# Two steps of a fused two-layer kernel multiplied as plain float32 instead of as split halves

**Profiler page.** How to read it: one execution, slowest core, us unless ns; L and a number is a source line. 1 busy time by engine, 2 the same in 40 slices (tenths; PEclk the granted TensorE clock), 3 DMA queues, 4 the chain that set the end, 5 groups by cost and what they waited for, 6 DMA issues and landing times.

```text
span 313.6 us, 4611 instructions
## 1 busy us (share of the span) xinstructions
PE 293.8 (94%) x1415; PEld 247.0 (79%) x1415; DVE 252.5 (81%) x421; ACT 176.1 (56%) x297; POOL 112.1 (36%) x103
## 2 busy tenths in 40 slices
PE   1395989999999999999999999999999999999996
PEld 1294878788888778888888888888888888888885
DVE  6899999999999999999996956928838649559341
ACT  3898999999899798586143413413505323234100
POOL 0899989799699957332000000000000000000000
PEclk9999799999999999999999999999999999999999
DMA  6964210111114000053028091370560640821202
GB/s 189 364 209 179 70 34 13 57 34 33 33 37 167 1 2 0 0 153 117 0 76 262 1 306 29 88 247 0 141 193 0 200 134 0 289 45 51 85 33 101
DMA packets 13476, 31.17 MB, mean 99 GB/s; under 512 B 2323, under 2 KB 7955, under 8 KB 12435
## 3 DMA queue, kind: packets, MB, share of 16 engines
q1 hardware_dynamic: 13458, 30.98, 31.6%
HBM read 22.58 MB, written 8.39 MB: 99 GB/s over the span
## 4 chain that ended last, share of the span: by engine, by line
PE 64%; DVE 15%; POOL 8%; issue 6%; ACT 5%; DMA 1%; DVEq 0%; SPq 0%; POOLq 0%; ACTq 0%
PE acc L1501 11%; PE acc L1500 11%; PE acc L1499 11%; DVE q_ps L1028 9%; PE q_ps L1499 5%; PE q_ps L1500 5%; PE q_ps L1501 5%; PE ps_u L1486 5%; PE acc L1380 5%; ACT mask L682 3%; PE acc L1388 2%; PE acc L1505 2%; POOL weff_lo L557 2%; POOL norm L530 2%; DVE q_ps L1023 1%
## 5 line engine op out<-in xcount | busy, mean ns | idle before, releaser
L1028 DVE SCALAR_TENSOR_TENSOR q_ps<-mask,dcb,q_ps 128x512 f32<-128x512 uint8 x96 | 71.7, 747 | 2.4 <-ACT mask L682 0.8
L682 ACT ACTIVATE mask<-norm,negbrk 128x512 uint8<-128x512 f32 x96 | 62.9, 718 | 1.2 <-DVE norm L1001 1.1
L1380 PE MATMUL acc<-w_hi,weff_hi 128*128 128x512 f32 x96 | 38.1, 397 | 1.0 <-ACT b_raw L698 0.6
L1380 PE MATMUL acc<-w_lo,weff_hi 128*128 128x512 f32 x96 | 37.5, 391 | 0.0
L1388 PE MATMUL acc<-w_hi,weff_lo 128*128 128x512 f32 x128 | 32.1, 393 | 0.0
L863 ACT ACTIVATE p_hl<-ps_u 128x256 fp32r<-128x256 f32 x8 | 3.1, 382 | 44.2 <-PE ps_u L1486 44.2
L557 POOL TENSOR_TENSOR weff_lo<-quan,weff_hi 128x256 fp32r<-128x256 f32 x32 | 24.1, 770 | 9.8 <-ACT weff_hi L691 9.6
L829 ACT ACTIVATE s_hi<-s_whole 128x1024 fp32r<-128x1024 f32 x8 | 8.5, 1064 | 32.8 <-DVE s_whole L1145 32.8
L1388 PEld LDWEIGHTS acc<-w_hi,weff_lo 128*128 128x128 f32 x128 | 23.2, 188 | 4.7 <-POOL weff_lo L557 0.4
L1499 PE MATMUL acc<-t_hi,s_hi 128*128 128x512 f32 x64 | 24.9, 389 | 0.0
L1500 PE MATMUL acc<-t_lo,s_hi 128*128 128x512 f32 x64 | 24.9, 389 | 0.0
(11 more groups left out here) (181 smaller groups left out, 819.2 us busy)
## 6 DMA issues: line engine op xcount, KB each, us to landing
x_raw<-xT SPq DMA_DIRECT2D x8, 1024.0 KB, 5.8
y_out<-y SPq DMA_DIRECT2D x14, 512.0 KB, 2.9
stage<-w SPq DMA_DIRECT2D x8, 512.0 KB, 6.0
b_raw<-lora_b SPq DMA_DIRECT2D x64, 64.0 KB, 3.7
wraw<-weight SPq DMA_DIRECT2D x14, 256.0 KB, 3.0
y_out<-y SPq DMA_DIRECT2D x3, 256.0 KB, 2.0
stage<-weight SPq DMA_DIRECT2D x2, 256.0 KB, 6.1
stage<-lora_a SPq DMA_DIRECT2D x8, 64.0 KB, 2.9
```

Source lines behind the costliest of these rows:

```text
L682: a.activation(mask[:, k % 2, i, :], norm[:, k % NN, :], ACT.Sign, bias=negbrk[:, i + 1:i + 2]).then_inc(mask_ready, 1)
L1028: v.scalar_tensor_tensor(out=bank, in0=mask[:, k % 2, n - 1, :], scalar=dcb[:, n:n + 1], in1=bank, op0=ALU.mult, op1=ALU.add).then_inc(sel ...
L1380: t_.matmul(acc[2 * i + h][:], weff_hi[:, k % 3, t, i * P:(i + 1) * P], w[:, j * OP + t, h * HB:(h + 1) * HB], start=j == 0 and n == 0 and ...
```

**Timings so far.**

| | before |
|---|---|
| time, median of 3 runs | 315.91 us (315.7 to 316.06) |
| profiled execution | 315.45 us, span 313.6 us |
| TensorE matmul busy | 293.8 us (94%), 1415 matmuls |
| VectorE busy | 252.5 us (81%) |
| ScalarE busy | 176.1 us (56%) |
| GpSimd busy | 112.1 us (36%), all in the first half |
| granted TensorE clock, mean | 0.995 |

**Reference program.**

```python
def L0(x, weight, scale_log, codebook, lora_A, lora_B):
    lora_delta = lora_B @ lora_A * 0.5
    cb = codebook / max(abs(codebook))            # 8 entries
    scale = exp(scale_log)                        # one per row and group of 128
    normalized = (weight + lora_delta) / scale
    thresholds = (cb[:-1] + cb[1:]) * 0.5
    w = (cb[searchsorted(thresholds, normalized)] - normalized) + normalized
    return x @ (w * scale + lora_delta).T         # w_eff, 1024 x 1024
def L1(x, ids, W, lora_A, lora_B):
    return x @ W + (x @ lora_A[ids]) @ lora_B[ids]
x = x + L0(x)                                     # 8 x 256 x 1024
return x + L1(x)
```

**Modification.** Steps 0 and 1 multiply `quan` with the loaded W tiles (identity added) as plain float32, one matmul in place of three, and their part of U likewise from an unsplit copy of A1 that ScalarE rearranges. Their `weff_hi` and `weff_lo` are no longer made. W's tiles 0 to 3 are split last, after tiles 4 to 7 and A1. W4 and W5 are loaded before A1. VectorE's passes for steps 1 to 4 and the programs of ScalarE and GpSimd are reordered; ScalarE takes a finished quarter of M after the next high half; steps 8 and 12 are also folded (GpSimd adds the norm to the delta, in place of a VectorE pass). Fifteen filling matmuls are left of eighteen.

```diff
...
@@ -256,8 +258,10 @@
         B0, A0, A1 = [("b0", 0), ("b0", 1), ("b0", 2)], [("a0", 0), ("a0", 1)], ("a1", 0)
         W = [("w", t) for t in range(DT)]
         SLOT = {"b0": 0, "a0": 1, "a1": 2, "w": 3}
-        SPLITS = [B0[0], A0[0], B0[1], B0[2], W[0], W[1], A0[1], A1, W[2], W[3], W[4], W[5], W[6], W[7]]
-        BY_POOL = [B0[1], B0[2], W[0], W[1], A0[1], W[2], W[3], A1, W[4], W[5], W[6], W[7]]
+        WHOLE = 2
+        SPLITS = [B0[0], A0[0], B0[1], B0[2], A0[1], W[4], W[5], W[6], A1, W[7], W[0], W[1], W[2], W[3]]
+        BY_POOL = [B0[1], B0[2], A0[1], W[4], W[5], W[6], A1, W[7], W[0], W[1], W[2], W[3]]
         BY_VECTOR = [B0[0], A0[0]]
         LAST = STEPS - 1
@@ -317,7 +321,7 @@
-        FOLDED = (7, 9, 10, 11, 13, 14, 15)
+        FOLDED = tuple(range(7, STEPS))
         def subtracted(k):
             return sum(1 if i in FOLDED else 2 for i in range(k)) + 1
...
@@ -425,10 +429,12 @@
             load_w(2)
             load_weight(3)
             load_w(3)
+            load_w(4)
+            load_w(5)
             sp.wait_ge(ids_in, 16)
             for b in range(NB):
                 load_a1(b)
-            for t in range(4, DT):
+            for t in range(6, DT):
                 load_w(t)
             for k in range(4, STEPS):
                 load_weight(k)
...
@@ -589,29 +595,27 @@
             normalise(1)
             diag(1)
             add_eye(0)
-            low(W[0])
-            low(W[1])
             weigh(2)
             normalise(2)
             diag(2)
             diag(3)
-            low_weff(0)
             low(A0[1])
-            normalise(3)
             diag(4)
             diag(5)
-            low(W[2])
-            low(W[3])
-            low_weff(1)
-            low(A1)
+            low(W[4])
+            normalise(3)
+            low(W[5])
             diag(6)
             diag(7)
-            low(W[4])
-            low(W[5])
+            low(W[6])
+            low(A1)
+            low(W[7])
+            low(W[0])
             low_weff(2)
-            low(W[6])
-            low(W[7])
+            low(W[1])
+            low(W[2])
             low_weff(3)
+            low(W[3])
             add_eye(5)
             for p in range(6, STEPS):
                 if p + 1 < STEPS:
...
@@ -694,6 +698,9 @@
             def take_m(q, bank):
                 act.wait_ge(m_acc, 4 * q + bank + 1)
+                if q == 0:
+                    low_wait(act, A1)
                 half = ((b11_raw, b12_raw) if q < 2 else (b21_raw, b22_raw))[bank % 2]
                 a.activation(half[:, q % 2 * QI + bank // 2, :], acc[bank][:], ACT.Copy).then_inc(m_raw, 1)
@@ -733,55 +740,54 @@
             act.wait_ge(brk_ready, 1)
             masks(0, range(0, 1))
             copy_delta(1)
-            masks(0, range(1, 4))
+            masks(0, range(1, NM))
+            copy_delta(2)
+            high(A0[1])
+            masks(1, range(NM))
+            copy_delta(3)
+            masks(2, range(0, 2))
+            high(W[4])
+            high(W[5])
+            stage_wait(act, A1)
+            a.activation(a1_whole[:].rearrange("p t (b r) -> p t b r", b=NB), staged(A1), ACT.Copy).then_inc(a1_turned, 1)
+            masks(2, range(2, NM))
+            copy_delta(4)
+            high(W[6])
+            high(A1)
+            masks(3, range(0, 3))
+            high(W[7])
+            masks(3, range(3, NM))
+            copy_delta(5)
             high(W[0])
-            masks(0, range(4, NM))
-            copy_delta(2)
-            masks(1, range(0, 2))
+            high_weff(2, 0)
             high(W[1])
-            masks(1, range(2, 4))
-            high_weff(0, 0)
-            high_weff(0, 1)
-            masks(1, range(4, NM))
-            copy_delta(3)
-            for piece in (A0[1], A1, W[2]):
-                high(piece)
-            masks(2, range(NM))
-            high_weff(1, 0)
-            copy_delta(4)
-            high(W[3])
-            high_weff(1, 1)
-            copy_delta(5)
-            high(W[4])
-            masks(3, range(0, 3))
-            high(W[5])
-            masks(3, range(3, NM))
-            copy_delta(6)
+            high_weff(2, 1)
             normalise(4)
             masks(4, range(0, 2))
-            high_weff(2, 0)
-            high_weff(2, 1)
+            high(W[2])
+            copy_delta(6)
             masks(4, range(2, NM))
-            for piece in (W[6], W[7]):
-                high(piece)
+            high_weff(3, 0)
+            high(W[3])
+            high_weff(3, 1)
+            normalise(5)
+            masks(5, range(0, 3))
             copy_delta(7)
-            normalise(5)
-            high_weff(3, 0)
-            masks(5, range(0, 1))
-            high_weff(3, 1)
-            masks(5, range(1, NM))
+            masks(5, range(3, NM))
             copy_delta(8)
             normalise(6)
+            masks(6, range(0, 2))
             for m in range(6, STEPS):
                 ended = m // NJ - 1 if m % NJ == 2 else None
                 older = m // NJ - 1 if m >= 7 and m % NJ == 3 and m < 17 else None
                 oldest = m // NJ - 2 if m >= 8 and m % NJ == 0 and m < 18 else None
-                if ended == 2:
+                high_weff(m - 2, 0)
+                if ended is not None:
                     for bank in range(4):
                         take_m(ended, bank)
-                high_weff(m - 2, 0)
                 if m >= 7 and m + 2 < STEPS:
                     copy_delta(m + 2)
                 if m > 6 and m in NORM_BY_A:
@@ -790,18 +796,11 @@
                     masks(m, range(0, 2))
                     high_weff(m - 2, 1)
                     masks(m, range(2, NM))
+                    if m == 9:
+                        masks(m + 1, range(0, 2))
                 else:
-                    masks(m, range(0, 2))
-                    if ended < 2:
-                        take_m(ended, 0)
-                        take_m(ended, 1)
-                        masks(m, range(2, 3))
-                        take_m(ended, 2)
-                        take_m(ended, 3)
-                    else:
-                        masks(m, range(2, 3))
                     high_weff(m - 2, 1)
-                    masks(m, range(3, 5))
+                    masks(m, range(2 if ended < 2 else 0, 5))
                     take_ut(ended)
                     masks(m, range(5, NM))
                 if older is not None and older < 2:
@@ -1047,9 +1046,13 @@
                     dve.wait_ge(passed, restored(k))
                     if k in FOLDED:
                         dve.wait_ge(folded, FOLDED.index(k) + 1)
-                    if k >= 3:
+                    if k >= 3 + WHOLE:
                         weff_hi_wait(dve, k - 3)
                         weff_lo_wait(dve, k - 3)
+                    elif k >= 3:
+                        dve.wait_ge(whole_mm, k - 3 + 1)
+                        weff_used_wait(dve, k - 3)
                     if k in DIAGONAL:
                         dve.wait_ge(eye_added, OP * (DIAGONAL.index(k) + 1))
                 c = (j * OP + t) * G + q * QI + g
@@ -1069,13 +1072,32 @@
             count(1, 1)
             for n in range(4):
                 dequantise(0, n)
-            for n in range(2, 7):
+            for n in range(2, 5):
                 count(1, n)
-                if n == 5:
+            for k in (1, 2, 3):
+                if k == 1:
+                    count(k, 5)
                     weigh(3)
-            WEIGH_AT = {2: 3, 3: 0, 4: 0}
-            for i in range(2, STEPS + 1):
+                else:
+                    weigh(k + 2)
+                    count(k, 5)
+                count(k, 6)
+                count(k + 1, 0)
+                minus_norm(k)
+                count(k + 1, 1)
+                plus_norm(k)
+                dequantise(k, 0)
+                dequantise(k, 1)
+                count(k + 1, 2)
+                dequantise(k, 2)
+                count(k + 1, 3)
+                dequantise(k, 3)
+                count(k + 1, 4)
+            weigh(6)
+            for n in range(5, 7):
+                count(4, n)
+            for i in range(5, STEPS + 1):
                 count(i, 0)
                 minus_norm(i - 1)
...
@@ -1355,14 +1375,12 @@
             def accumulate_u(k):
                 q, j = k // NJ, k % NJ
                 first, last_step = j == 0, j == NJ - 1
-                if k == 0:
-                    low_wait(pe, A1)
                 if first and q:
                     pe.wait_ge(ut_sb, q)
                 for t in range(OP):
                     o = j * OP + t
                     hi, lo = weff_hi[:, k % 3, t, :], weff_lo[:, k % 3, t, :]
-                    t_.matmul(ps_u[:, 0:QC], a1_hi[:, o, :], hi, start=first and t == 0, stop=False)
+                    t_.matmul(ps_u[:, 0:QC], a1_hi[:, o, :], hi, start=first and t == 0 and q > 0, stop=False)
                     t_.matmul(ps_u[:, 0:QC], a1_lo[:, o, :], hi, start=False, stop=False)
```

(79 more changed lines are left out.)

**Effect.** Slower: a run takes 0.6% more time than it did.

| | before | after |
|---|---|---|
| time, median | 315.76 us (315.48 to 316.06) | 317.57 us (317.42 to 318.67) |
| profiled execution, span | 313.6 us | 315.6 us |
| mean granted TensorE clock | 0.995 | 0.995 |
| TensorE matmul busy | 293.8 us | 296.2 us |
| VectorE busy | 252.5 us | 251.8 us |

The ratio is 1.006, with a 95% interval of 1.0048 to 1.0072: the kernel is 1.8 us slower. The profiled execution took 317.42 us.

The account below looks back on a forecast made before the run. The prediction took VectorE to bound the kernel up to 108 us, with TensorE almost level. VectorE's 0.8 us of idle time plus 0.7 us for a folded pass gave 1.5 us off 315.9: 314.4 us, range 312.8 to 316.3.

Parts of the forecast that it names:

- That plain products would cost TensorE up to 3.7 us more than the split ones: Steps 0 and 1 on TensorE: bill between 4.0 us less and 3.7 us more, the upper end expected.
- The lower bound: Plain 512-column product on TensorE takes at least 0.44 us, scaled from four 128-column plain float32 transposes in 0.44 us.
- That TensorE would be 2 to 4 us ahead by step 2: TensorE at step 2: some 2 to 4 us ahead, from filled waiting, recovered clock and three fewer warm-up products.
- The 3.23 us for which TensorE had idled ahead of step 1: TensorE's wait before the second step: 3.23 us, filled because plain products need neither rounded halves nor W's splits.
- The 1.7 us counted for the lowered clock behind this hole: TensorE after the wait before the second step: clock of 0.83 costs about 1.7 us of 10, counted as gain.
- That VectorE sets the pace up to 108 us: Up to 108 us VectorE's dequantised tiles set the pace; VectorE idles only 0.9 us from 31 to 108 us.
- its 0.8 us of idle time: VectorE from 26.6 to 108 us: gains perhaps 0.8 us of the 1.0 us that it idles.
- the folded pass of step 8: Step 8: VectorE saves one pass of about 0.69 us, now folded on GpSimd.
- the forecast gain of 1.5 us: Whole kernel: VectorE's 0.8 us of idle time plus 0.7 us for one pass, 1.5 us off 315.9 us.
- That little of TensorE's lead reaches the end: From step 2 to the end: little of TensorE's 2 to 4 us lead shortens the total, since VectorE sets the pace.
- The other side: Step 2: GpSimd's low halves late, TensorE pays 3.7 us and waits, VectorE's masks held up; near 317.0 us; slower 0.20.

**Why the prediction was wrong.**

The main cause: the change brings TensorE to step 4 early, it waits there 2.60 us for ScalarE to empty the four banks that hold the first quarter of M, and its clock falls to 1.2 GHz for the next products (granted clock 0.54 from 56.40 to 60.10 us, 1.00 from 41 to 52 us and again from 60.10 to 61.90 us), so that 16 of them take 5.49 us instead of 3.65. With unused matmuls put in that wait, and step 3's part of U moved behind them, about 1.1 us of the 1.8 came back (1.0023 of the time before, instead of 1.006). The rest is that the banks are taken 0.92 us later, because the change put two delta products (low-rank weight updates) further back in TensorE's program and ScalarE waits for them (0.47 and 0.60 us). With these moved forward the banks came 0.5 us earlier and the kernel took 316.8 to 317.0 us in most executions; in the two whose mean clock was 1.00 it took 315.5 and 315.6 us, without any unused matmul. With the delta products moved forward and the wait filled, it took 315.65 us against 315.94 before, level.

- **That plain products would cost TensorE up to 3.7 us more than the split ones:** near enough. They take 0.82 us each at step 0 and 0.86 at the end of step 1, against 0.69 for three passes, 2.1 to 2.7 us more for sixteen (48 single passes are gone, not 48 products of three passes). The lower bound, scaled from plain transposes, was no guide at all. The Trainium skill, "FP8 and Floating Point Precision", section "TensorE Precision Notes", says that true FP32 makes four passes through the array. The trace comes near: 0.82 to 0.86 us is 3.6 to 3.7 times the 0.23 us of one pass.
- **That TensorE would be 2 to 4 us ahead by step 2:** right in direction and too small, 4.9 us (36.21 against 41.12 us). The 3.23 us for which TensorE had idled ahead of step 1 are gone, but not for the reason given, that plain products need neither rounded halves nor W's splits. By its row the wait ended with VectorE, and what waited was a delta product; the change puts step 0's part of U and four plain products ahead of that delta product. The 1.7 us counted for the lowered clock behind this hole was real on TensorE (its next 16 products took 5.27 us, and 3.7 at full clock) and worth nothing: with that hole filled in the kernel before, its time was 0.9997 of what it had been, since TensorE then waited longer for VectorE and ScalarE before step 2.
- **That VectorE sets the pace up to 108 us, and that its 0.8 us of idle time and the folded pass of step 8 would come off the end:** this step failed, and with it the forecast gain of 1.5 us. VectorE gained nothing ahead of step 4: its first pass of step 6 starts at 54.57 us, and before at 54.45. And behind step 4 it isn't VectorE that holds the end: TensorE runs from step 4's end to step 15 in 66.0 us, 65.9 before, with one wait of 0.58 us where it had one of 0.39 before. By these waits no more than 0.39 us could have come off there through faster VectorE work. The chain of waits of the kernel before ran through VectorE in that stretch; TensorE's own list of waits was the better witness.
- **That little of TensorE's lead reaches the end:** this is the other step that failed. A lead put at nothing cost 1.8 us: it became a wait, the wait lowered the clock, and ScalarE waited for delta products that now stood further back. Leaving out half of step 1's plain products made TensorE ready still earlier (it waited 2.38 us before step 2 instead of 0.37), and the kernel 1.6 us slower again (319.25 us against 315.83 before).
- **The other side, that GpSimd would be late with step 2's low halves and that masks would be held up, to 317.0 us:** the time was near (317.57 us) by luck, the mechanism was another. TensorE never waits for a low half at step 2 (0.37 us for a high one is all). Masks were held up: VectorE waited 0.46, 0.48 and 2.05 us for them behind step 4, at 58.66, 85.91 and 112.46 us, and for none there before. But TensorE did not wait for VectorE in that stretch, so nothing of it reached the end.

What stays open: whether some order of ScalarE's program could turn the lead into time. Three orders that took first the banks, then also step 4's second rounded half, then also U's bank ahead of step 6's normalised tiles and masks ended at 317.04, 317.79 and 317.53 us; each moved the wait, since VectorE then lost 1.7 to 2.3 us for step 6's normalised tiles. Open too is why an execution of one and the same program keeps the full clock or loses it.

**What to carry to other kernels.**

Before speeding up the engine that runs ahead, find the next point where it must wait for others and ask when they get there; time saved ahead of that point is idle time, and here TensorE's idle time cost a second time through the clock. When engines wait for each other in a ring (delta products for ScalarE, emptied banks for TensorE), put the small pieces that another engine needs early in the program of the engine that runs ahead. And read who sets the pace from an engine's own waits, not from its busy share or from the chain alone.

**What the runs showed of the hardware.**

- At step 4 TensorE's products ran at 0.43 us each, and a few microseconds later the same products ran at 0.23 to 0.24 again: the two levels of its clock, 1.2 and 2.4 GHz. The granted clock was 0.54 from 56.40 to 60.10 us and 1.00 from 60.10 to 61.90 us. Ahead of that fall TensorE had done nothing for 2.60 us. The Trainium skill, "TensorE: Matmul & The Clock Gate", section "What's actually happening", says that a gate passes either half or all of the clock's pulses and that being throttled is the default that activity lifts. The trace agrees with the two levels.
- The same program falls to either side from one execution to the next. With the banks taken first, executions at a mean clock of 1.00 and of 0.993 to 0.995 differed by about 1.2 us, with the two delta products moved by about 1.3 us. Such a spread in the times is itself a reason to look at the granted clock of each execution.
- Matmuls whose result nobody reads were worth their time: 23 of them, about 0.12 us each, put where TensorE was idle, with step 3's part of U behind them, gave back 1.1 us.
